# Two layers of graph attention and neighbour averaging: transposes in batches of four tiles, row sums on GpSimd, adjacency loaded by sub-tiles

## The chip, the cores and the metric

The program runs on one core of a Trainium2 chip. The metric is device time in microseconds (us); three executions of the kernel before gave 3222.23, 3222.39 and 3226.79 us, so the median is 3222.39. The engines are named as in the profile: PE is TensorE (PEld its weight loads), DVE is VectorE, ACT is ScalarE, POOL is GpSimd, SP is SyncE, which only issues DMAs here.

## The reference, cut to what matters

```python
# layer 0: eight heads of masked attention; n = 4096 rows, 64 columns a head
h = relu(layernorm(x))                       # x: 4096 x 512
q = h.reshape(n, 8, 64).transpose(1, 0, 2) * 64 ** -0.5
k, vv = (the same reshape of x2 and of v)
scores = einsum('hnd,hmd->hnm', q, k)
scores = where(adj > 0, scores, -9e15)       # adj: 4096 x 4096, int32
attn = softmax(scores, axis=-1)
x = x + einsum('hnm,hmd->hnd', attn, vv)
# layer 1: mean over at most the first 64 neighbours of each row, two linear maps
h = relu(layernorm(x))
keep = (adj > 0) & (cumsum(adj > 0, axis=1) <= 64)
xj = leaky_relu((keep @ h / max(count, 1)) @ W_nb.T + b_nb)
xi = leaky_relu(h @ W_line.T + b_line)
x = x + xi + where(count > 0, xj, 0)
```

## The kernel before, in words

Four parts run one after the other: `attention_inputs` (layernorm of x, the queries turned and written to HBM), `attention` (layer 0, three quarters of the time), `linear` and `neighbours` (layer 1). The change touches `attention`, and `attention_inputs` where that loads the first adjacency.

**Steps and cycles.** A step is one head's block of 256 query rows; there are 128 steps, 16 to a head, taken in pairs p of two. A step has four cycles (`CYCLES`), so there are 512 cycles, counted here from 0, and a pair has eight (k = 0 to 7). A cycle handles two tiles, m = 0 and 1. A tile is 32 query rows against all 4096 keys. It is laid out over 128 partitions as four ranges of 1024 keys: partition group r holds the 32 rows against keys of range r, 1024 f32 in a partition. Everything is f32.

**What each engine does in a cycle.** The work of one tile is spread over several cycles; `cycle_at(p, k, lag)` tells which earlier cycle an engine serves, and w is that cycle's number in its step.

- PE (`cycle`, line 390): the scores of the cycle's two tiles (line 386; matmuls of 64 rows by 32 columns that fill the array in eight pieces, into the PSUM tensor `ps`, one half per tile); then, for the two tiles of two cycles ago (`T_LAG`), four transposes of 128 x 128 (line 406, into `pt`), which turn the last 256 of each partition's 1024 columns; then, once in a step, the fold of a finished output (line 415); then a burst of 16 matmul instructions of probabilities times values for an older step (line 439, into `po`; four bursts to a step); then, once in a step, at lag `SUM_LAG` = 6, eight instructions that add and spread the row sums of a step (line 448, into `sums`).
- DVE (line 474): for each tile the masked scores, written to SBUF, with their row maximum (line 700, a custom operation; `cmax`); the 32 x 32 block transposes of the first 768 columns of each of the last cycle's tiles (line 496), and between these two the maximum over the four ranges (line 499, `top` from `laid`). Once in a step the reciprocal of the row sums (line 505). In the first 64 cycles it also turns adjacency into an additive bf16 mask, half a tile of 128 rows by 4096 in a cycle (`MaskSteps.convert`, line 148), last in the cycle.
- ACT (line 527): exp of the last cycle's two tiles with the row sums (line 539, `rsum`), then the copy of the four PE transposes from `pt` to SBUF (line 546); once in a step two small copies of the output (lines 531 and 553).
- POOL (line 646): four copies that lay the ranges' maxima side by side once the second masked tile is there (line 653, `laid`), and after DVE's reduction four copies that spread the negated maximum over the partitions (line 658, `nmax`), which the exp needs. In the first 64 cycles, behind every second cycle, also four DMA issues that bring one tile of 128 adjacency rows (`adjacency`, lines 629 and 139; the DMA turns int32 into bf16). There are two slots for adjacency, taken in turn; a tile's load waits until the tile two before it has been converted.
- SP issues the loads of queries and of stored masks, and the stores of masks and outputs.

**Order.** Each engine runs its own list in program order, and only semaphores tie them. The scores of a tile wait until DVE has read the tile before in the same half of `ps` (line 381); the masked scores wait for the scores; the reduction waits for `laid`; the block transposes and PE's transposes wait for exp. A load of adjacency tile t is issued behind cycle 2t - 6 and its two halves are converted at the ends of cycles 2t - 4 and 2t - 3; both conversions wait for all four DMAs of the tile (line 146).

## Time and profile before

| | us |
|---|---|
| median of three runs | 3222.39 |
| the profiled execution, its own time | 3224.99 |
| its span, first to last instruction | 3223.3 |
| PE busy | 3056.2 (95% of the span) |
| DVE busy | 2867.1 (89%) |
| ACT busy | 1921.3 (60%) |
| POOL busy | 898.5 (28%) |

Busy times are sums over an engine's instructions with overlaps counted once. Matmuls are pipelined and their ends are modelled, so start times are the safer reading on PE. `attention` lies between about 80 and 2460 us of the span; cycles 0 to 64, in which adjacency is converted, end near 445 us, and from there to 2438 us the cycles repeat. The times in a timeline row are the start and the length of a group of like instructions that run together; what stands in brackets is idle time of that engine ahead of it and what ended it.

### The profile page before, as it was taken

Reading aid. Unit: us, or ns where it says so; the run is one execution under the profiler, and the core shown is the slowest. Engines: PE = TensorE matmul, PEld = TensorE weight load, DVE = VectorE, ACT = ScalarE, POOL = GpSimd, SP = SyncE. Lnnn points to the kernel's source line nnn. Section 1 sums busy time; section 2 is a strip of 40 time slices with the busy share of each in tenths; the row PEclk is TensorE's granted clock in tenths of the full one; section 3 lists DMA queues with packets and bytes.
Section 4 is the critical chain, followed back from the end, with each engine's and each line's share of the span. In section 5 each row is a group of like instructions: output and inputs, shape, how many; then the busy total and the mean of one; then the engine's idle time right before and its main releaser. Section 6 shows DMA issues by size and latency. Waiting matters only on the chain. (4 is left out here: it accounts for less than half of the span.)

```text
span 3223.3 us, 90306 instructions
## 1 busy us (share of the span) xinstructions
PE 3056.2 (95%) x31488; PEld 1611.1 (50%) x31488; DVE 2867.1 (89%) x4696; ACT 1921.3 (60%) x3384; POOL 898.5 (28%) x4400
## 2 busy tenths in 40 slices
PE   3798899999999999999999999999997997899999
PEld 2243344444444444444444444444443443788887
DVE  5798899999999999999999999999995665899996
ACT  4455566666666666666666666666663222455554
POOL 1454533333333333233333333333331000111110
PEclk9899999999999999999999999999998998999999
DMA  8989954334433433343343334333332342888885
GB/s 266 228 199 199 198 189 155 130 129 146 142 132 125 158 131 134 123 156 129 130 156 130 130 130 156 130 131 132 131 126 63 104 115 75 169 182 180 179 182 123
DMA packets 312408, 477.54 MB, mean 148 GB/s; under 512 B 184400, under 2 KB 225360, under 8 KB 282448
## 3 DMA queue, kind: packets, MB, share of 16 engines
q1 hardware_dynamic: 280016, 389.61, 38.2%
q0 software_dynamic: 32128, 83.90, 13.3%
q8 instruction: 228, 3.74, 0.5%
q14 instruction: 36, 0.29, 0.0%
HBM read 406.32 MB, written 67.11 MB: 147 GB/s over the span
## 5 line engine op out<-in xcount | busy, mean ns | idle before, releaser
L539 ACT ACTIVATE pr<-pr,nmax 128x1024 f32<-128x1024 f32 x1024 | 1168.3, 1142 | 797.4 <-POOL nmax L658 797.4
L700 DVE CUSTOM_DVE_ANT_0 pr<-ps,mask 128x1024 f32<-128x1024 f32 x1024 | 1203.6, 1211 | 32.1 <-PE ps L386 20.6
L386 PE MATMUL ps<-k_st,q_st 64*32 64x512 f32 x16384 | 1025.5, 605 | 65.4 <-DVE cmax L700 42.0
L496 DVE STREAM_TRANSPOSE pr<-pr 128x768 f32<-128x768 f32 x1024 | 988.2, 965 | 2.3 <-ACT pr L539 2.2
L439 PE MATMUL po<-pr,v_st 128*64 128x256 f32 x6144 | 743.3, 384 | 4.1 <-DVE pr L496 4.1
L653 POOL COPY laid<-cmax 32x2 f32<-32x2 f32 x2048 | 358.8, 175 | 1297.8 <-DVE cmax L700 1224.5
L439 PEld LDWEIGHTS po<-pr,v_st 128*64 128x64 f32 x6144 | 408.5, 137 | 215.0 <-issue 45.2
L386 PEld LDWEIGHTS ps<-k_st,q_st 64*32 64x32 f32 x16384 | 251.1, 106 | 520.7 <-issue 517.9
L658 POOL COPY nmax<-top 32x2 f32<-32x2 f32 x2048 | 379.8, 185 | 241.3 <-DVE top L499 178.6
L406 PEld LDWEIGHTS pt<-ident,pr 128*128 128x128 f32 x2048 | 215.9, 141 | 437.8 <-issue 432.8
L1112 PE MATMUL p_o<-y_hi,keep_t 128*128 128x512 f32 x1024 | 401.2, 392 | 33.4 <-ACT keep_t L1070 33.4
L1112 PE MATMUL p_o<-y_lo,keep_t 128*128 128x512 f32 x1024 | 400.7, 391 | 0.0
L406 PE MATMUL pt<-ident,pr 128*128 128x128 f32 x2048 | 337.3, 287 | 2.0 <-ACT pt_sb L546 2.0
L1025 DVE TENSOR_TENSOR_SCAN keep<-edge 128x4096 bf16<-128x4096 bf16 x32 | 278.1, 8692 | 36.7 <-DMA turned<-keep 13.3
L546 ACT ACTIVATE pt_sb<-pt 128x512 f32<-128x512 f32 x512 | 293.5, 573 | 5.8 <-PE pt L406 5.8
L1070 ACT ACTIVATE keep_t<-turned 128x1024 fp32r<-128x1024 bf16 x128 | 136.0, 1063 | 205.4 <-PE p_o L1112 198.5
L439 PE MATMUL po<-pt_sb,v_st 128*64 128x256 f32 x2048 | 249.2, 385 | 0.0
L1091 POOL DMA_DIRECT2D weights<-mask_scr x128 | 70.3, 551 | 637.3 <-DVE keep L1033 365.7
L1112 PEld LDWEIGHTS p_o<-y_hi,keep_t 128*128 128x128 f32 x1024 | 193.9, 189 | 75.1 <-ACT keep_t L1070 34.6
L923 PE MATMUL pl<-weights,ht 128*128 128x512 f32 x512 | 229.0, 601 | 0.0
L1112 PEld LDWEIGHTS p_o<-y_lo,keep_t 128*128 128x128 f32 x1024 | 193.7, 189 | 40.4
L539 ACT ACTIVATION_READ_ACCUMULATOR pr<-pr,nmax 128x1 f32 x1024 | 190.9, 186 | 0.0
(74 smaller groups left out, 1561.6 us busy)
## 6 DMA issues: line engine op xcount, KB each, us to landing
mask<-mask_scr SPq DMA_DIRECT2D x224, 1024.0 KB, 5.0
weights<-in_adj POOLq DMA_DIRECT2D x128, 256.0 KB, 7.4
mask_scr<-mask SPq DMA_DIRECT2D x64, 512.0 KB, 6.5
weights<-mask_scr POOLq DMA_DIRECT2D x128, 256.0 KB, 6.1
q_st<-q_scr SPq DMA_DIRECT2D x256, 64.0 KB, 4.5
q_scr<-qt SPq DMA_DIRECT2D x32, 256.0 KB, 3.8
k_st<-in_x2t POOLq DMA_DIRECT2D x16, 512.0 KB, 7.4
v_st<-in_v POOLq DMA_DIRECT2D x8, 1024.0 KB, 10.9
```

What stands on the lines that cost most here:

```text
L386: last = pe.matmul(ps[QT * r:QT * r + QT, m, half, :], q_st[dims, a, QT * j:QT * j + QT], c.k_st[e][dims, r, :], start=True, stop=True)
L406: last = pe.matmul(pt[:, m, y, :], pr[a][:, 2 * w + m, XW + y * P:XW + (y + 1) * P], c.ident[:, :], is_transpose=True, start=True, stop=True)
L439: last = pe.matmul(po[half * DH:(half + 1) * DH, a, 0:ROWS], values[:, BK * w + x + half, :], moving, start=w == 0 and x == 0, stop=w == B ...
L496: dve.transpose(columns, columns).then_inc(s_xt, 1)
L539: act.activation(pr[a][:, j, :], pr[a][:, j, :], ACT.Exp, bias=nmax[:, (k - 1) % 2, m:m + 1], accum_out=rsum[:, a, j:j + 1]).then_inc(s_ex ...
L546: act.activation(pt_sb[:, a, 2 * w:2 * w + 2, :, :], pt[:, :, :, :], ACT.Copy).then_inc(s_pt, 1)
L653: last = pool.tensor_copy(laid[:, r, :], cmax[QT * r:QT * r + QT, k % 2, :])
L658: last = pool.tensor_copy(nmax[QT * r:QT * r + QT, k % 2, :], top[:, :])
L700: return dve.tensor_tensor_reduce(out=out, in0=scores, in1=mask, scale=1.0, scalar=LOWEST, op0=ALU.add, op1=ALU.max, accum_out=top)
L923: last = pe.matmul(dst[:, b, :], ht[:, b, k, :], weights[:, n, k, :], start=k == 0, stop=k == KB - 1)
L1025: dve.tensor_tensor_scan(keep[:, b, :], edge[b][:, :], edge[b][:, :], -float(KEEP), ALU.add, ALU.min).then_inc(s_seen, 1)
L1112: last = pe.matmul(p_o[:, i, :], keep_t[:, g % 2, m, :], y[:, G * g + m, :], start=(g == 0 and m == 0 and s == 0), stop=(g == NG - 1 and m ...
```

## The change

Three things are changed in `attention`.

1. PE's transposes are issued only where w is odd, for the four tiles of two cycles together (eight transposes instead of four), into `pt`, which has two PSUM banks instead of one; ACT copies the eight in one instruction. The bank comes from `sums`, which is gone.
2. The row sums are no longer added by PE matmuls. POOL lays the four ranges' sums side by side (four copies), adds them in two `tensor_tensor` instructions, each behind a wait for POOL's own result before it (`add_ranges`, once in a step, behind cycle 4s + 4), and a cycle later spreads them over the partitions with four copies (`spread_sums`). DVE's reciprocal reads the SBUF tensor `den`.
3. An adjacency load is half a tile, two DMAs of 32 whole rows each (a quarter of the tile's rows over all 128 partitions), issued behind every cycle instead of four DMAs behind every second. Half b of tile t waits for the conversion of half b of tile t - 2, has a semaphore of its own, and is issued behind cycle 2t - 8 + b; it is converted, as before, at the end of cycle 2t - 4 + b. In `first_pair` the order behind a cycle is `adjacency`, `add_ranges`, `spread_sums`.

```diff
--- before.py
+++ after.py
@@ -129,21 +129,21 @@
 
     def __init__(self, c, sem):
         self.c = c
-        self.s_adj = [sem(f"s_adj{b}") for b in range(2)]
+        self.s_adj = [[sem(f"s_adj{k}{b}") for b in range(2)] for k in range(2)]
         self.s_conv = sem("s_conv")
         self.s_mask = [[sem(f"s_mask{k}{b}") for b in range(2)] for k in range(MPP)]
 
-    def load(self, pool, adj, t, k):
-
-        for a in range(RANGES):
-            pool.dma_start(self.c.adj_raw[QT * a:QT * a + QT, k % 2, :].rearrange("i (j c) -> i j c", c=TW),
-                           adj[bass.ds(t * P, P), a * TW:(a + 1) * TW].rearrange("(j i) c -> i j c", i=QT))\
-                .then_inc(self.s_adj[k % 2], 16)
+    def load(self, pool, adj, t, k, b):
+
+        for j in range(TPB // 2 * b, TPB // 2 * b + TPB // 2):
+            pool.dma_start(self.c.adj_raw[:, k % 2, j * TW:(j + 1) * TW],
+                           adj[bass.ds(t * P + j * QT, QT), :].rearrange("i (a c) -> a i c", c=TW))\
+                .then_inc(self.s_adj[k % 2][b], 16)
 
     def convert(self, dve, p, k, b):
 
         cols = slice(b * (N // 2), (b + 1) * (N // 2))
-        dve.wait_ge(self.s_adj[k % 2], 16 * RANGES * (MPP // 2 * p + k // 2 + 1))
+        dve.wait_ge(self.s_adj[k % 2][b], 16 * (TPB // 2) * (MPP // 2 * p + k // 2 + 1))
         ge(dve, self.s_mask[k % MPP][b], 16 * (p + k // MPP))
         dve.tensor_scalar(self.c.mask[k % MPP][:, cols], self.c.adj_raw[:, k % 2, cols], 0, NEG,
                           ALU.is_le, ALU.mult).then_inc(self.s_conv, 1)
@@ -290,12 +290,14 @@
                 pool.affine_select(out=tile, in_=tile, compare_op=ALU.not_equal, fill=1.0,
                                    base=base, pattern=[[-1, width]], channel_multiplier=1).then_inc(c.s_ident, 1)
             pool.wait_ge(s_x[LG - 1], 16)
-            masks.load(pool, adj, 0, 0)
+            for b in range(2):
+                masks.load(pool, adj, 0, 0, b)
             for half in range(2):
                 pool.dma_start(c.k_st[0][half * DH:(half + 1) * DH], key_halves(x2t, slice(0, DH))[half])\
                     .then_inc(s_k0, 16)
             pool.dma_start(c.v_st[0][:, :, :], v[0]).then_inc(s_v0, 16)
-            masks.load(pool, adj, 1, 1)
+            for b in range(2):
+                masks.load(pool, adj, 1, 1, b)
             pool.wait_ge(s_k0, 32)
             pool.wait_ge(s_v0, 16)
 
@@ -340,17 +342,21 @@
+    laid_sums = sb("laid_sums", [QT, RANGES, TILES])
+    half_sums = sb("half_sums", [QT, 2, TILES])
+    whole_sums = sb("whole_sums", [QT, TILES])
+    den = sb("den", [P, RB])
 
     ps = psum("ps", [P, 2, 2, KW])
-    pt = psum("pt2", [P, 2, TB, P])
+    pt = psum("pt2", [P, 4, TB, P])
     po = psum("po", [P, 2, KW])
-    sums = psum("sums", [P, RB])
-
-    s_qk, s_msk, s_laid, s_top, s_max, s_exp, s_xt, s_t, s_pt, s_pv, s_o, s_sum, s_fold, s_rden, s_att = (
-        sem(f"s_{n}") for n in ("qk", "masked", "laid", "top", "max", "exp", "x_turned", "t", "pt", "pv",
+
+    s_qk, s_msk, s_laid, s_top, s_laid_sums, s_half_sums, s_whole_sums, s_max, s_exp, s_xt, s_t, s_pt, s_pv, s_o, s_sum, s_fold, s_rden, s_att = (
+        sem(f"s_{n}") for n in ("qk", "masked", "laid", "top", "laid_sums", "half_sums", "whole_sums",
+                                "max", "exp", "x_turned", "t", "pt", "pv",
                                 "o", "sum", "fold", "rden", "att"))
     s_q = [sem(f"s_q{a}") for a in range(2)]
     s_k = [sem(f"s_k{e}") for e in range(2)]
@@ -398,14 +404,14 @@
                     scores(2 * n, s, a, 2 * w, 0, e)
                     scores(2 * n + 1, s, a, 2 * w + 1, 1, e)
                 u, s, a, w, turning = cycle_at(p, k, T_LAG)
-                if turning:
+                if turning and w % 2 == 1:
                     pe.wait_ge(s_exp, 2 * u + 2)
-                    ge(pe, s_pt, u)
-                    for m in range(2):
+                    ge(pe, s_pt, u - 1)
+                    for m in range(4):
                         for y in range(TB):
-                            last = pe.matmul(pt[:, m, y, :], pr[a][:, 2 * w + m, XW + y * P:XW + (y + 1) * P],
+                            last = pe.matmul(pt[:, m, y, :], pr[a][:, 2 * w - 2 + m, XW + y * P:XW + (y + 1) * P],
                                              c.ident[:, :], is_transpose=True, start=True, stop=True)
-                    last.then_inc(s_t, 1)
+                    last.then_inc(s_t, 2)
                 u, s, a, w, done = cycle_at(p, k, O_LAG)
                 if done and w == 0:
                     pe.wait_ge(s_o, s + 1)
@@ -439,17 +445,6 @@
                             last = pe.matmul(po[half * DH:(half + 1) * DH, a, 0:ROWS], values[:, BK * w + x + half, :],
                                              moving, start=w == 0 and x == 0, stop=w == BURSTS - 1 and x == BK - 2)
                     last.then_inc(s_pv, 1)
-                _, s, a, w, summing = cycle_at(p, k, SUM_LAG)
-                if summing and w == 0:
-                    pe.wait_ge(s_exp, TILES * s + TILES)
-                    ge(pe, s_rden, s)
-                    for j in range(2):
-                        for half in range(2):
-                            last = pe.matmul(sums[half * DH:(half + 1) * DH, :],
-                                             c.side[:, QT * j:QT * j + DH],
-                                             rsum[:, a, :].rearrange("p (b j) -> p b j", j=TPB)[:, :, 2 * half + j],
-                                             start=j == 0, stop=j == 1)
-                    last.then_inc(s_sum, 1)
 
             for p in range(2):
                 for k in range(CPP):
@@ -502,7 +497,7 @@
                     if m == 0 and summed and w == 0:
                         dve.wait_ge(s_sum, s + 1)
                         ge(dve, s_att, s - 1)
-                        dve.reciprocal(rden[:, a, :], sums[:, :]).then_inc(s_rden, 1)
+                        dve.reciprocal(rden[:, a, :], den[:, :]).then_inc(s_rden, 1)
                 t = PRE_MASKS + k // 2
                 if converting and (not isinstance(p, int) or MPP * p + t < NB):
                     if not isinstance(p, int) or MPP * p + t >= MPP:
@@ -539,11 +534,11 @@
                         act.activation(pr[a][:, j, :], pr[a][:, j, :], ACT.Exp, bias=nmax[:, (k - 1) % 2, m:m + 1],
                                        accum_out=rsum[:, a, j:j + 1]).then_inc(s_exp, 1)
                 u, s, a, w, turning = cycle_at(p, k, T_LAG)
-                if turning:
+                if turning and w % 2 == 1:
                     act.wait_ge(s_t, u + 1)
-                    if w == 0:
+                    if w == 1:
                         ge(act, s_pv, BURSTS * (s - 2) + BURSTS)
-                    act.activation(pt_sb[:, a, 2 * w:2 * w + 2, :, :], pt[:, :, :, :], ACT.Copy).then_inc(s_pt, 1)
+                    act.activation(pt_sb[:, a, 2 * w - 2:2 * w + 2, :, :], pt[:, :, :, :], ACT.Copy).then_inc(s_pt, 2)
                 u, s, a, w, done = cycle_at(p, k, ATT_LAG)
                 if done and w == 0:
                     act.wait_ge(s_fold, s + 1)
@@ -626,11 +621,12 @@
 
         @block.gpsimd
         def _(pool):
-            def adjacency(t, k):
-
-                pool.wait_ge(masks.s_conv, 2 * (t - 1))
+            def adjacency(t, k, b):
+
+
+                pool.wait_ge(masks.s_conv, 2 * (t - 2) + b + 1)
                 passed(pool, s_pool_passed)
-                masks.load(pool, adj, t, k)
+                masks.load(pool, adj, t, k, b)
 
             def load_head(h, e):
 
@@ -658,23 +654,57 @@
                     last = pool.tensor_copy(nmax[QT * r:QT * r + QT, k % 2, :], top[:, :])
                 last.then_inc(s_max, 1)
 
+            def add_ranges(p, k):
+
+
+                _, s, a, w, there = cycle_at(p, k, CYCLES)
+                if there and w == 0:
+                    pool.wait_ge(s_exp, TILES * s + TILES)
+                    passed(pool, s_pool_passed)
+                    for r in range(RANGES):
+                        last = pool.tensor_copy(laid_sums[:, r, :], rsum[QT * r:QT * r + QT, a, :])
+                    last.then_inc(s_laid_sums, 1)
+                    pool.wait_ge(s_laid_sums, s + 1)
+                    passed(pool, s_pool_passed)
+                    pool.tensor_tensor(half_sums[:, :, :], laid_sums[:, 0:2, :], laid_sums[:, 2:4, :], ALU.add)\
+                        .then_inc(s_half_sums, 1)
+                    pool.wait_ge(s_half_sums, s + 1)
+                    passed(pool, s_pool_passed)
+                    pool.tensor_tensor(whole_sums[:, :], half_sums[:, 0, :], half_sums[:, 1, :], ALU.add)\
+                        .then_inc(s_whole_sums, 1)
+
+            def spread_sums(p, k):
+
+
+                _, s, a, w, there = cycle_at(p, k, CYCLES + 1)
+                if there and w == 0:
+                    pool.wait_ge(s_whole_sums, s + 1)
+                    ge(pool, s_rden, s)
+                    passed(pool, s_pool_passed)
+                    for j in range(TPB):
+                        last = pool.tensor_copy(den[QT * j:QT * j + QT, :],
+                                                whole_sums[:, :].rearrange("p (b j) -> p b j", j=TPB)[:, :, j])
+                    last.then_inc(s_sum, 1)
+
             def pair(p):
                 for k in range(CPP):
                     cycle(p, k)
-
-            def first_pair(p, count=MPP):
+                    add_ranges(p, k)
+                    spread_sums(p, k)
+
+            def first_pair(p):
 
                 for k in range(CPP):
                     cycle(p, k)
-                    if k % 2 == 0 and (not isinstance(p, int) or p > 0 or k > 0):
-                        m = (k - 2) // 2 % MPP
-                        q = p if k > 0 else p - 1
-                        t = MPP * q + PRE_MASKS + 2 + m
-                        if not isinstance(t, int) or t < NB:
-                            adjacency(t, PRE_MASKS + m)
+                    t = MPP * p + PRE_MASKS + 2 + k // 2
+                    if not isinstance(t, int) or t < NB:
+                        adjacency(t, PRE_MASKS + k // 2, k % 2)
+                    add_ranges(p, k)
+                    spread_sums(p, k)
 
             for t in range(PRE_MASKS, PRE_MASKS + 2):
-                adjacency(t, t)
+                for b in range(2):
+                    adjacency(t, t, b)
             load_head(1, 1)
             for p in range(2):
                 first_pair(p)
@@ -693,6 +723,9 @@
                 head(2 * g - 1, 2 * g, 0)
                 head(2 * g, 2 * g + 1, 1)
             head(H - 1, None, None)
+            for k in range(2):
+                add_ranges(PAIRS, k)
+                spread_sums(PAIRS, k)
 
 
 def masked(dve, out, scores, mask, top):
```

## Rows read from the trace of the kernel before

**Rows 1.** Stretches: length, busy PE, PEld, DVE, ACT, POOL, clock, DMA share, GB/s
```profile
120.00:440.00 320.00, 282.71 (x3256) 125.62 (x3248) 280.74 (x477) 177.36 (x336) 154.98 (x569) 0.95 0.89 205
1400.00:2000.00 600.00, 596.84 (x7515) 285.67 (x7515) 573.45 (x975) 409.35 (x774) 192.38 (x1078) 1.00 0.40 137
```

**Rows 2.** Timeline of PE over one step: start us, length us, instructions
```profile
1504.44 1.95 PE L386 MATMUL ps<-k_st,q_st 64*32 64x512 f32 x32
1506.32 0.66 PE L406 MATMUL pt<-ident,pr 128*128 128x128 f32 x4
1506.91 1.95 PE L439 MATMUL po<-pr,v_st 128*64 128x256 f32 x16
...
1508.96 1.95 PE L386 MATMUL ps<-k_st,q_st 64*32 64x512 f32 x32
1513.31 1.95 PE L386 MATMUL ps<-k_st,q_st 64*32 64x512 f32 x32
...
1522.22 1.09 PE L386 MATMUL ps<-k_st,q_st 64*32 64x512 f32 x16
```

**Rows 3.** Timeline of PE, cut off inside the transposes; then of PEld
```profile
1506.32 0.55 PE L406 MATMUL pt<-ident,pr 128*128 128x128 f32 x3
...
1504.90 0.15 PEld L386 LDWEIGHTS ps<-k_st,q_st 64*32 64x32 f32 x8 [0.28 <-issue]
```

**Rows 4.** Timeline of DVE while it is behind PE, cycles 82 to 90
```profile
522.70 1.17 DVE L700 CUSTOM_DVE_ANT_0 pr<-ps,mask 128x1024 f32<-128x1024 f32 x1
...
532.56 1.21 DVE L700 CUSTOM_DVE_ANT_0 pr<-ps,mask 128x1024 f32<-128x1024 f32 x1
533.70 0.96 DVE L496 STREAM_TRANSPOSE pr<-pr 128x768 f32<-128x768 f32 x1
534.80 0.15 DVE L499 TENSOR_REDUCE top<-laid 32x2 f32<-32x8 f32 x1
535.77 1.17 DVE L700 CUSTOM_DVE_ANT_0 pr<-ps,mask 128x1024 f32<-128x1024 f32 x1
...
557.63 1.17 DVE L700 CUSTOM_DVE_ANT_0 pr<-ps,mask 128x1024 f32<-128x1024 f32 x1
```

**Rows 5.** Timeline of POOL over one cycle of the repeating stretch
```profile
1508.33 0.82 POOL L653 COPY laid<-cmax 32x2 f32<-32x2 f32 x4 [2.57 <-DVE cmax L700]
1509.51 0.83 POOL L658 COPY nmax<-top 32x2 f32<-32x2 f32 x4 [0.35 <-DVE top L499]
1512.86 0.82 POOL L653 COPY laid<-cmax 32x2 f32<-32x2 f32 x4 [2.52 <-DVE cmax L700]
```

**Rows 6.** POOL's groups, 0 to 10 us: busy us, mean ns | idle before
```profile
L290 POOL TENSOR_SCALAR_AFFINE_SELECT side<-side 128x32 f32<-128x32 f32 x12 | 2.5, 212 | 1.7
L280 POOL TENSOR_SCALAR_AFFINE_SELECT ident<-ident 128x128 f32<-128x128 f32 x1 | 0.3, 287 | 0.2 <-POOL ident L278 0.2
```

**Rows 7.** Group of ACT's copies from `pt`, 1400 to 2000 us
```profile
L546 ACT ACTIVATE pt_sb<-pt 128x512 f32<-128x512 f32 x134 | 76.8, 573 | 0.7 <-PE pt L406 0.7
```

**Rows 8.** Groups of instructions, 120 to 440 us; DMA issues of the page
```profile
L700 DVE CUSTOM_DVE_ANT_0 pr<-ps,mask 128x1024 f32<-128x1024 f32 x117 | 137.7, 1209 | 1.5 <-PE ps L386 1.5
L148 DVE TENSOR_SCALAR mask<-weights 128x2048 bf16<-128x2048 bf16 x55 | 36.4, 661 | 28.5 <-DMA weights<-in_adj 21.0 <-issue 7.5
...
weights<-in_adj POOLq DMA_DIRECT2D x128, 256.0 KB, 7.4
```

**Rows 9.** Timeline of POOL in the converting stretch
```profile
280.60 2.33 POOL L139 DMA_DIRECT2D weights<-in_adj  x4 [0.18 <-issue]
...
284.60 1.35 POOL L658 COPY nmax<-top 32x2 f32<-32x2 f32 x4 [0.35 <-DVE top L499]
288.35 0.82 POOL L653 COPY laid<-cmax 32x2 f32<-32x2 f32 x4 [2.40 <-DVE cmax L700]
```

**Rows 10.** Timeline of DVE, the end of cycle 30
```profile
289.29 0.95 DVE L496 STREAM_TRANSPOSE pr<-pr 128x768 f32<-128x768 f32 x1
293.23 0.70 DVE L148 TENSOR_SCALAR mask<-weights 128x2048 bf16<-128x2048 bf16 x1 [2.99 <-DMA weights<-in_adj]
```

## What the change will do to the time

> **What bounds the kernel now.** I read the stretches of `attention` first, then PE's and DVE's timelines over one step, then DVE where it is late, then POOL.
>
> In the repeating stretch PE is busy 596.84 of 600 us and DVE 573.45 [rows 1]; busy shares don't say which of two nearly full engines sets the pace, start times do. PE's score groups start at 1504.44, 1508.96, 1513.31 and, two cycles on, 1522.22 [rows 2]: a step takes 17.78 us. A plain cycle takes 4.35, the one with the row sums 4.52, the one with the fold the rest. PE starts one group where the last one ends, so PE sets this pace, and what leaves its list shortens the step.
>
> How far? After a stall DVE is behind PE and catches up; then its own pace shows. Eight cycles, two steps, take it from 522.70 to 557.63 [rows 4]: 17.46 us a step. That is only 0.32 under PE's 17.78, and it is the next bound. It has POOL in it: the reduction starts 1.10 after the block transposes do, which last 0.96, because it waits for `laid` [rows 4].
>
> In the converting stretch neither is full: PE 282.71 and DVE 280.74 of 320 us, with the DMA engines at a share of 0.89 [rows 1]. There are 117 masked tiles in it, 58.5 cycles of 5.47 us, and DVE stood 28.5 us before its conversions, mostly for adjacency DMAs [rows 8], up to 2.99 us at a time [rows 10].
>
> The sum is made against the profiled execution, 3224.99 us (span 3223.3, so 1.7 around it); that is 2.6 above the median of 3222.39, and I take 2.6 off at the end.
>
> **Row sums off PE.** Eight instructions a step go. The cycle that has them is 4.52 long, the plain one 4.35 [rows 2]: 0.17 us a step.
>
> **Transposes in fours of tiles.** Of the last two transposes each adds 0.11: three take 0.55, four 0.66 [rows 2, 3]. All four occupy PE from 1506.32 to 1506.91, 0.59 us [rows 2]. A cycle that has eight grows by 4 x 0.11 = 0.44; a cycle that has none loses 0.59, if the values' matmuls then start where the transposes did. A group of eight score instructions takes 0.15 + 0.28 = 0.43 [rows 3]; the four groups from 1504.44, at 0.43 to 0.46, would let the next work in at about 1506.18, and it comes at 1506.32. So changing from the scores' shape to another costs about 0.14, which the values' matmuls may pay too (loss 0.59) or not (0.73). Saved in two cycles: 0.15 to 0.29; in a step 0.30 to 0.58. If the change of shape costs more towards the 64-column weights, the saving could be nothing. I take 0.30, since every change of shape that PE makes here leaves such a gap. The Trainium skill, "TensorEngine Tiling (Array Packing)", Key Properties, says that changing the tiling mode, and not only the tile, drains TensorE. By that rule the values' matmuls pay, and 0.30 is the number; the trace agrees, with the 0.14 ahead of the transposes.
>
> PE's step would be 17.78 - 0.17 - 0.30 = 17.31 us (17.0 to 17.6), under DVE's 17.46 at the value I take. A long cycle (4.79) after a short one (3.76) costs nothing: the scores of a tile only need DVE to have left that half of `ps`, and DVE's first masked operation of 1.17 us [rows 4] ends 1.7 us before PE now comes back to it.
>
> ACT's copy of two tiles is 0.573 us [rows 7]. For four I take 1.05, at most 1.15, every second cycle; exp waits for `nmax` more than 1 us a cycle, and the copy fits there. The bank is free again long before the next eight transposes, two cycles later. At 1.15 nothing changes; were the copy 2 us, exp would be late by about 0.3 every second cycle.
>
> **POOL's new work, repeating stretch.** Count from the start of DVE's reduction. `nmax` copies start 0.32 later and last 0.83 [rows 5], so they end at 1.15. `laid` of the next cycle is due when DVE's second masked operation is over: from the reduction 0.97 to the first masked operation [rows 4], 1.12 to the second, 1.14 to its end, 0.08 for the accumulator, and POOL's copies start about 0.16 after: 3.47. In between, once a step, `add_ranges` has four copies (0.82), 0.17 for a wait on its own result, an addition T, 0.17, an addition T. It ends at 1.15 + 0.83 + 0.34 + 2T = 2.32 + 2T. There is no row of an addition on POOL. The lower bound is a `laid` copy, 0.82 for four with 0.215 from one to the next, so 0.18 [rows 5]; above it stand 0.212 for 128 x 32 and 0.287 for 128 x 128 [rows 6]. The operands here are 32 x 16 and 32 x 8 f32, nearest to the first two, so T = 0.2, and the end is 2.7, 0.75 us early. At 0.287 it is still 0.6 early. It would be late from T = 0.57. `spread_sums` is 0.13 + 0.82 behind `nmax` and ends at 2.1. So the additions are hidden in POOL's wait for DVE (2.52 to 2.57 us [rows 5]). The reciprocal needs the sums a cycle later; it does not wait. The Trainium skill, "GPSIMD Engine Reference", Elementwise side-by-side cycle accounting, gives 4497 ns for such an addition over 2048 elements a partition, 2.2 ns an element; my estimate from it is some 35 ns above the dispatch for 16 elements, and the sum would be the same.
>
> **Repeating stretch, sum.** The step falls to the larger of 17.31 and 17.46: 0.32 saved. From 445 to 2438 us there are 447 cycles, 111.8 steps: 35.8 us. Where POOL now stalls DVE at a head's load or a loop's end, PE took up part of it, which a late DVE can't; where PE stalls, DVE now has cover. I set these against each other. 36 us.
>
> **Converting stretch.** The old load of tile t goes out behind cycle 2t - 6 and is needed at the end of 2t - 4: two cycles, of which the issue takes 2.33 us [rows 9] and the landing 7.4 after each issue [rows 8]. The new one has four cycles, 19 us or more. DVE's 28.5 us of waiting for it should go. The new DMAs are as large (a quarter tile each) but write 128 partitions instead of 32; no row shows that shape, and a landing of up to 16 us would still be in time. What is late next? First the DMA engines: at a share of 0.89 and 5.47 us a cycle they work 4.87 us a cycle, so they allow at best about 4.9. DVE's own cycle with a conversion: 17.46 / 4 + 0.57 = 4.93. Both leave room from 5.47.
>
> Second POOL. The fourth `nmax` copy is held up by DVE's conversion: the four last 1.35 instead of 0.83 [rows 5, 9]. The new load waits for that same conversion, to 1.65 after the reduction, then two DMAs of 0.58 [rows 9] with 0.25 to 0.74 ahead of them: it ends at 3.1 to 3.6. `laid` is due at 288.35 - 284.60 + 0.32 = 4.07 [rows 9]. A cycle with only the load is in time. In the cycle with `add_ranges`, 0.82 + 0.34 + 0.4 = 1.56 come on top: 4.6 to 5.2, late by 0.6 to 1.1. In the one with `spread_sums`, 0.82: 3.9 to 4.4, late by up to 0.35. DVE waits for it, so 0.6 to 1.45 a step; I take 1.0. A step then takes 4 x 4.93 + 1.0 = 20.7 against 4 x 5.47 = 21.9: 1.2 saved, over 14 steps 17 us; the first two steps are held by DMAs of many kinds at once and I count nothing there. Bounds: nothing, if the DMA engines can't be driven closer to full; 30 us, if POOL is not late.
>
> **Sum.** 3224.99 - 36 - 17 = 3172 for an execution like the profiled one; less 2.6: 3169.5. I say 3171.
>
> **The rivals.**
> 1. PE stays the bound: leaving the scores' shape for the values costs as much as the transposes' own changes, so batching saves nothing. For it: no row shows that change of shape. Against it: the gap ahead of the transposes is no longer than one weight load. The step is 17.61: 19 us, with 17 from converting: 3187.
> 2. Converting gains nothing: POOL's additions and copies behind two DMAs take back what the earlier load gives, or the DMA engines are the limit, already at 0.89. The step elsewhere still gains: 3187.
> 3. POOL is in time in the converting stretch as well, and loads are never waited for: 3224.99 - 36 - 30 - 2.6 = 3156.
> 4. Slower: POOL's additions are dear, and `laid`, which DVE waits for in each cycle, comes late once a step. From T = 0.57 it is late by 2T - 1.14, and from T = 0.73 the gain of 0.32 is gone. At T = 0.9 it is 0.66 a step: 74 us over 111.8 steps, against 36 gained, and converting gains only 17 - 16 x 1.4, about -5: 3222.4 + 38 + 5 = 3265. For it: the slack was already nothing on the `laid` side and no addition has run on POOL. Against it: every POOL row of such a size is under 0.3.
>
> **How the numbers follow.** Forecast 0.52; rival 1 0.12; rival 2 0.16; rival 3 0.09; rival 4 0.11. The forecast's own spread is 3162 to 3180 (additional 0.15 of PE either way doesn't matter, POOL's lateness does). The range for 8 in 10 reaches over rivals 1 to 3: 3152 to 3200. A measurement tells 0.2%, 6.4 us, from no change: faster 0.85, since all but rival 4 lie 30 us under the median or more and I leave 0.04 for a small sum of misses; same 0.04; slower 0.11.
>
> **What would show it.** Score groups about 17.46 us a step apart with PE showing waits for DVE's masked operation, and DVE back to back: the forecast; PE back to back at 17.6: rival 1. Values' matmuls that start 1.9 us after the scores in cycles without transposes: the 0.59. Additions on POOL near 0.2, `laid` never the last releaser by more than the 0.14 of now: their cover holds; idle time before the reduction, over 1 us a step after 445 us: rival 4. In the converting stretch no DVE wait for adjacency, and POOL late behind `add_ranges` by 0.6 to 1.1: the forecast; still waits for DMAs at a share near 1: rival 2. The prediction is wrong if the time is above 3200, or below 3152.

## The result and the profile after

| | before | after |
|---|---|---|
| median of four runs each, us | 3223.23 | 3198.81 (3195.12 to 3201.11) |
| ratio, 95% interval | | 0.9906 (0.9882 to 0.9929) |
| profiled execution, us | 3224.99 | 3198.23 (span 3196.5) |

The change made the kernel 24.4 us faster by the medians, 26.8 by the profiled executions. The forecast was 51.4 under its median, 3171 in a range of 3152 to 3200: the time is inside, 1.2 us from the upper end, with one of the four executions at 3201.11, so that it is inside owes something to luck. Half the gain is missing. (The ratio's interval stands for 23 to 38 us, so the difference of the medians is at its lower end. What follows is read from one profiled execution of each kernel.)

Where it went shows when both traces are cut by DVE's first masked operation of a cycle:

| part of the span, us | before | after | difference | forecast |
|---|---|---|---|---|
| cycles 0 to 8 | 46.5 | 52.1 | +5.6 | 0 |
| cycles 8 to 64 (converting) | 308.7 | 300.6 | -8.1 | -17 |
| cycles 64 to 511 (repeating) | 1999.5 | 1969.9 | -29.6 | -36 |
| after cycle 511, the same code | 784.9 | 790.3 | +5.4 | 0 |

The last part is between 783.9 and 798.3 in the profiled executions below, and the change has nothing in it, so I give the 5.4 no cause.

The same two stretches of the kernel after, the columns as in [rows 1]:

```profile
120.00:440.00 320.00, 277.44 (x3200) 120.92 (x3208) 285.04 (x490) 176.15 (x308) 204.46 (x730) 0.96 0.96 209
1400.00:2000.00 600.00, 594.70 (x7323) 274.39 (x7304) 573.47 (x983) 405.32 (x711) 259.42 (x1431) 0.99 0.40 137
```

While adjacency is converted, POOL is busy 204 us instead of 155 and the DMA share rose from 0.89 to 0.96, yet DVE is busy only 4 us more. Elsewhere PE has 192 instructions fewer in 600 us, which agrees with a faster step and fewer instructions in it; what sets the pace must again be read from start times. PE over one step, against [rows 2]:

```profile
1486.37 1.95 PE L392 MATMUL ps<-k_st,q_st 64*32 64x512 f32 x32
1488.25 1.09 PE L412 MATMUL pt<-ident,pr 128*128 128x128 f32 x8
1489.27 1.95 PE L445 MATMUL po<-pr,v_st 128*64 128x256 f32 x16
1491.15 1.95 PE L392 MATMUL ps<-k_st,q_st 64*32 64x512 f32 x32
1493.03 1.95 PE L445 MATMUL po<-pt_sb,v_st 128*64 128x256 f32 x16
1494.90 2.16 PE L392 MATMUL ps<-k_st,q_st 64*32 64x512 f32 x32
1496.99 1.09 PE L412 MATMUL pt<-ident,pr 128*128 128x128 f32 x8
...
1503.88 1.95 PE L392 MATMUL ps<-k_st,q_st 64*32 64x512 f32 x32
```

The step is 1503.88 - 1486.37 = 17.51 us. The short cycle is 1494.90 - 1491.15 = 3.75, the long one 4.78 (forecast 3.76 and 4.79). In a cycle without transposes the values' matmuls start 1.88 after the scores, where the transposes start in the others. And the third group of scores takes 2.16 instead of 1.95: there, I take it, PE waits for DVE to leave its half of `ps`; DVE's second masked operation in that stretch ends 0.9 us after the group begins, when its second half is due. DVE in that step:

```profile
1497.85 1.19 DVE L733 CUSTOM_DVE_ANT_0 pr<-ps,mask 128x1024 f32<-128x1024 f32 x1
1498.97 0.08 DVE L733 DVE_READ_ACCUMULATOR2_ANT cmax<- 128x1 f32 x1
1498.97 1.22 DVE L733 CUSTOM_DVE_ANT_0 pr<-ps,mask 128x1024 f32<-128x1024 f32 x1
1500.12 0.08 DVE L733 DVE_READ_ACCUMULATOR2_ANT cmax<- 128x1 f32 x1
1500.12 0.97 DVE L491 STREAM_TRANSPOSE pr<-pr 128x768 f32<-128x768 f32 x1
1501.23 0.15 DVE L494 TENSOR_REDUCE top<-laid 32x2 f32<-32x8 f32 x1
```

It has no idle bracket anywhere, and its reduction starts 1.11 behind the block transposes, as in [rows 4]. DVE's path, with POOL's `laid` copies in it, is now the bound; e7 and e9 below test that. POOL beside it, against [rows 5]:

```profile
1479.65 0.84 POOL L654 COPY nmax<-top 32x2 f32<-32x2 f32 x4 [0.35 <-DVE top L494]
1480.55 0.85 POOL L665 COPY laid_sums<-rsum 32x8 f32<-32x8 f32 x4
1481.58 0.21 POOL L669 TENSOR_TENSOR half_sums<-laid_sums 32x16 f32<-32x16 f32 x1 [0.18 <-POOL laid_sums L665]
1481.97 0.19 POOL L673 TENSOR_TENSOR whole_sums<-half_sums 32x8 f32<-32x8 f32 x1 [0.18 <-POOL half_sums L669]
1482.81 0.83 POOL L649 COPY laid<-cmax 32x2 f32<-32x2 f32 x4 [0.65 <-DVE cmax L733]
```

The additions take 0.21 and 0.19 us, and behind them POOL still waits 0.65 us for DVE. In the converting stretch the groups are, against [rows 8]:

```profile
L139 POOL DMA_DIRECT2D weights<-in_adj x104 | 70.0, 676 | 51.4 <-DVE mask L148 48.9 <-issue 2.3
L148 DVE TENSOR_SCALAR mask<-weights 128x2048 bf16<-128x2048 bf16 x55 | 35.4, 643 | 0.0
L494 DVE TENSOR_REDUCE top<-laid 32x2 f32<-32x8 f32 x60 | 8.9, 148 | 33.4 <-POOL laid L649 29.3
```

DVE's 28.5 us of waiting for adjacency are gone, and 33.4 us ahead of the reduction have come in their place. POOL's timeline there, against [rows 9], shows who is late:

```profile
225.82 1.39 POOL L654 COPY nmax<-top 32x2 f32<-32x2 f32 x4 [0.35 <-DVE top L494]
227.91 1.33 POOL L139 DMA_DIRECT2D weights<-in_adj  x2 [0.71 <-DVE mask L148]
229.29 0.85 POOL L665 COPY laid_sums<-rsum 32x8 f32<-32x8 f32 x4
...
230.91 0.83 POOL L649 COPY laid<-cmax 32x2 f32<-32x2 f32 x4
...
234.11 1.38 POOL L139 DMA_DIRECT2D weights<-in_adj  x2 [0.68 <-DVE mask L148]
235.53 0.84 POOL L685 COPY den<-whole_sums 32x2 f32<-32x2 f32 x4
236.43 0.83 POOL L649 COPY laid<-cmax 32x2 f32<-32x2 f32 x4
```

`laid` starts at 230.91 without a wait; DVE had its maxima ready at 229.4. The same wait from DVE's side:

```profile
226.50 0.65 DVE L148 TENSOR_SCALAR mask<-weights 128x2048 bf16<-128x2048 bf16 x1
...
229.36 0.08 DVE L733 DVE_READ_ACCUMULATOR2_ANT cmax<- 128x1 f32 x1
...
231.77 0.15 DVE L494 TENSOR_REDUCE top<-laid 32x2 f32<-32x8 f32 x1 [1.44 <-POOL laid L649]
...
237.29 0.15 DVE L494 TENSOR_REDUCE top<-laid 32x2 f32<-32x8 f32 x1 [0.73 <-POOL laid L649]
```

### The profile page after: what moved, and what is told of

Its sections match the earlier page's. It is cut to its first block and busy times, and to the rows that moved or that the text cites. A ratio compares the mean times of both kernels' runs of the same rounds, so it can differ in the third digit from the quotient of the medians.

```text
span 3196.5 us, 89498 instructions
## 1 busy us (share of the span) xinstructions
PE 3014.4 (94%) x30464; PEld 1557.2 (49%) x30464; DVE 2846.2 (89%) x4696; ACT 1895.4 (59%) x3128; POOL 1165.1 (36%) x5680
## 5 line engine op out<-in xcount | busy, mean ns | idle before, releaser
L392 PE MATMUL ps<-k_st,q_st 64*32 64x512 f32 x16384 | 1040.0, 605 | 73.7 <-DVE cmax L733 53.2
L392 PEld LDWEIGHTS ps<-k_st,q_st 64*32 64x32 f32 x16384 | 241.6, 106 | 601.0 <-issue 600.4
L654 POOL COPY nmax<-top 32x2 f32<-32x2 f32 x2048 | 389.5, 190 | 242.9 <-DVE top L494 180.2
L412 PEld LDWEIGHTS pt<-ident,pr 128*128 128x128 f32 x2048 | 222.5, 142 | 223.1 <-issue 204.4
L1058 DVE TENSOR_TENSOR_SCAN keep<-edge 128x4096 bf16<-128x4096 bf16 x32 | 278.1, 8691 | 41.4 <-DMA turned<-keep 15.3
L412 PE MATMUL pt<-ident,pr 128*128 128x128 f32 x2048 | 283.4, 282 | 3.2 <-ACT pr L534 3.2
L541 ACT ACTIVATE pt_sb<-pt 128x1024 f32<-128x1024 f32 x256 | 256.5, 1002 | 2.1 <-PE pt L412 2.1
L445 PEld LDWEIGHTS po<-pt_sb,v_st 128*64 128x64 f32 x2048 | 135.9, 136 | 166.0 <-ACT pt_sb L541 90.5
```

The lines of the kernel that those rows point to most:

```text
L392: last = pe.matmul(ps[QT * r:QT * r + QT, m, half, :], q_st[dims, a, QT * j:QT * j + QT], c.k_st[e][dims, r, :], start=True, stop=True)
L412: last = pe.matmul(pt[:, m, y, :], pr[a][:, 2 * w - 2 + m, XW + y * P:XW + (y + 1) * P], c.ident[:, :], is_transpose=True, start=True, sto ...
L445: last = pe.matmul(po[half * DH:(half + 1) * DH, a, 0:ROWS], values[:, BK * w + x + half, :], moving, start=w == 0 and x == 0, stop=w == B ...
L541: act.activation(pt_sb[:, a, 2 * w - 2:2 * w + 2, :, :], pt[:, :, :, :], ACT.Copy).then_inc(s_pt, 2)
L654: last = pool.tensor_copy(nmax[QT * r:QT * r + QT, k % 2, :], top[:, :])
L1058: dve.tensor_tensor_scan(keep[:, b, :], edge[b][:, :], edge[b][:, :], -float(KEEP), ALU.add, ALU.min).then_inc(s_seen, 1)
```

## The experiments

The kernel before, run beside them, had medians of 3224.57 (e1 to e4), 3225.70 (e5 to e8) and 3226.50 (e9, e10). "Converting" is cycles 8 to 64, "repeating" cycles 66 to 511, both of the profiled execution (before: 308.7 and 1989.2; after: 300.6 and 1961.1), "step" the undisturbed step, the mean of two that follow each other (before 17.78, after 17.49: 17.42 and 17.56 in turn).

| | median us | ratio (95%) | 0 to 8 | converting | repeating | step |
|---|---|---|---|---|---|---|
| e1_sums_only | 3215.00 | 0.9976 (0.9966, 0.9986) | 46.5 | 309.4 | 1979.8 | 17.60 |
| e2_adj_only | 3200.40 | 0.9926 (0.9909, 0.9942) | 51.4 | 280.7 | 1985.8 | 17.78 |
| e3_no_adj | 3197.43 | 0.9927 (0.9909, 0.9945) | 46.1 | 310.9 | 1959.5 | 17.47 |
| e4_no_adds | 3181.68 | 0.9870 (0.9853, 0.9886) | 52.2 | 280.0 | 1969.5 | 17.55 |
| e5_later | 3183.82 | 0.9860 (0.9841, 0.9879) | 52.3 | 285.3 | 1961.3 | 17.48 |
| e6_order | 3192.87 | 0.9886 (0.9866, 0.9907) | 50.4 | 293.7 | 1957.2 | 17.47 |
| e7_three | 3168.21 | 0.9815 (0.9786, 0.9845) | 51.4 | 291.8 | 1937.4 | 17.30 |
| e8_three_later | 3149.52 | 0.9751 (0.9732, 0.9770) | 48.2 | 276.2 | 1937.5 | 17.30 |
| e9_three_before | 3221.17 | 0.9979 (0.9968, 0.9990) | 45.4 | 306.8 | 1988.7 | 17.78 |
| e10_shape32 | 3161.36 | 0.9789 (0.9766, 0.9812) | 46.2 | 293.5 | 1938.7 | 17.30 |

### One part at a time

**e1_sums_only**: the kernel before with part 2 of the change alone; transposes and adjacency are those of before.

```diff
# against the kernel before
-    sums = psum("sums", [P, RB])
+    den = sb("den", [P, RB])
...
-                        dve.reciprocal(rden[:, a, :], sums[:, :]).then_inc(s_rden, 1)
+                        dve.reciprocal(rden[:, a, :], den[:, :]).then_inc(s_rden, 1)
```

> The row sums go to GpSimd; transposes stay two tiles a cycle and adjacency is loaded as before. My theory: in the repeating stretch VectorE's own pace of 17.49 us a step bounds the changed kernel, and TensorE's list without the sums is 17.78 - 0.17 = 17.61, so here TensorE still bounds: a step 17.60 to 17.61, against 17.49 in the changed kernel. Rival (batching is what gains, the sums' removal is taken back by GpSimd's copies): 17.75 or more. In the converting stretch the additions and copies on GpSimd stand ahead of or behind four DMA issues: DVE waits for laid by about 1 us in the cycle that has both. Time about 3205 to 3212.

The step is 17.60: 0.18 for the sums, so 0.11 of the 0.29 is left for batching together with DVE as the next bound. The time missed: 3215, above 3212. The repeating stretch takes 21.6 us more than its steady steps (the kernel before: 11.1), with cycles 255 and 383, where loops begin anew, at 11.7 and 11.9 us (the kernel before: 7.9 and 6.4). Why they are longer here stays open.

**e2_adj_only**: the kernel before with part 3 alone.

```diff
# against the kernel before
-            masks.load(pool, adj, 0, 0)
+            for b in range(2):
+                masks.load(pool, adj, 0, 0, b)
...
-    def load(self, pool, adj, t, k):
+    def load(self, pool, adj, t, k, b):
...
```

> Only the adjacency loads change: half a tile behind every cycle; row sums on TensorE and transposes as before. My theory: what took back the gain in the converting stretch is GpSimd's lateness behind the additions (29.3 us of VectorE waiting for laid from 120 to 440 us in the changed kernel), not the DMA engines. Without the additions VectorE waits neither for adjacency nor for laid, a cycle is 4.93 to 5.0, and cycles 8 to 64 take 278 to 285 us instead of 308.7 before and 300.6 in the changed kernel; the start up to cycle 8 keeps its loss of 5 us. Rival (the DMA engines are the bound, with three packets of 4 bytes to each data packet now): 300 us. Repeating stretch 17.78 a step. Time 3200 to 3206 by the theory, 3218 by the rival.

Converting falls by 28.0 us and the start loses 4.9. Its stretch from 120 to 440 us, and DVE's group there:

```profile
120.00:440.00 320.00, 302.27 (x3548) 133.94 (x3556) 304.57 (x520) 190.65 (x361) 181.60 (x615) 0.98 0.99 218
L148 DVE TENSOR_SCALAR mask<-weights 128x2048 bf16<-128x2048 bf16 x56 | 36.1, 644 | 8.0 <-issue 8.0
```

DVE is 305 us busy of 320. The DMA engines are driven to a share of 0.99 here, so 0.89 was not their limit, and the earlier load is worth what the prediction's rival 3 gave it, as long as POOL has no sums to add.

**e3_no_adj**: the kernel after with part 3 taken back.

```diff
# against the kernel after
-    def load(self, pool, adj, t, k, b):
+    def load(self, pool, adj, t, k):
...
-        dve.wait_ge(self.s_adj[k % 2][b], 16 * (TPB // 2) * (MPP // 2 * p + k // 2 + 1))
+        dve.wait_ge(self.s_adj[k % 2], 16 * RANGES * (MPP // 2 * p + k // 2 + 1))
```

> The changed kernel with the old adjacency loads (four DMAs behind every second cycle). My theory: the repeating stretch is that of the changed kernel, 17.49 a step; the converting stretch has both the waits for adjacency and lateness of laid behind the additions in the cycles where the DMA issues stand ahead of them, so cycles 8 to 64 take 308 to 315 us; the start up to cycle 8 takes 46.5 us again. Time about 3198 to 3206, so that the adjacency change is worth 0 to 8 us in the changed kernel. Rival (the new loads gave nothing): 3193.

The median is 3197.43, the kernel after 3198.81, and the two ratios' intervals lie over each other. The time was expected at 3198 or above and is a little under. In the changed kernel the adjacency's part gains 10.3 us in the converting stretch and gives 6.0 back at the start; alone (e2) it is worth 0.74%, 24 us. The parts don't add up, because parts 2 and 3 spend POOL's time in the same cycles, as the next run shows.

### Who makes POOL late

**e4_no_adds**: the kernel after without `add_ranges` and `spread_sums`. The reciprocal becomes a copy of two of the unadded sums, and DVE waits for the exps ahead of it instead of for the sums.

```diff
# against the kernel after
-                    add_ranges(p, k)
-                    spread_sums(p, k)
...
-                        dve.reciprocal(rden[:, a, :], den[:, :]).then_inc(s_rden, 1)
+                        dve.tensor_copy(rden[:, a, :], rsum[:, a, 0:RB]).then_inc(s_rden, 1)
```

> The changed kernel without the adding on GpSimd: the ten copies and additions of a step are left out and the reciprocal is a copy of two of the sums, so the output is not the reference's. My theory: VectorE's pace in the repeating stretch is its own and stays at 17.45 to 17.49; the converting stretch loses the wait for laid, cycles 8 to 64 take 278 to 285 us. Time 3170 to 3182. Rival (GpSimd's additions slow VectorE in the repeating stretch, through the shared port or late laid): 17.3 a step or less there, 20 us more.

Converting takes 280.0: POOL's new work costs the 20.6 us between that and 300.6. The step is 17.55, no shorter than with the additions, so outside the converting stretch they are hidden, and rival 4 falls. It is 0.06 longer because of what stands in for the reciprocal: that copy starts 0.18 and 0.20 us behind the reduction in alternate steps, the reciprocal of the kernel after 0.09 and 0.17, which is 0.06 less on the mean. The same POOL cycle as above:

```profile
227.33 1.33 POOL L139 DMA_DIRECT2D weights<-in_adj  x2 [0.69 <-DVE mask L148]
229.04 0.83 POOL L649 COPY laid<-cmax 32x2 f32<-32x2 f32 x4 [0.39 <-DVE cmax L726]
```

With the load alone POOL is in time with 0.39 us to spare. `add_ranges` brings 229.29 to 230.91, 1.62 us, which leaves it 1.2 late; DVE's bracket says 1.44 where it says 0.15 in a cycle in time.

**e5_later**: each load goes out one cycle later, so that it waits for the conversion of the cycle before and not for the one that DVE does now.

```diff
# against the kernel after
-                    t = MPP * p + PRE_MASKS + 2 + k // 2
-                    if not isinstance(t, int) or t < NB:
-                        adjacency(t, PRE_MASKS + k // 2, k % 2)
+                    half = k + 2 * MPP - 1
+                    t = MPP * p + half // 2
+                    if not isinstance(t, int) or PRE_MASKS + 2 <= t < NB:
+                        adjacency(t, half // 2, half % 2)
```

> The changed kernel with each adjacency half loaded behind the cycle after (2t - 7 + b), so that GpSimd's wait for the conversion is over when it gets there. My theory: GpSimd is late in the converting stretch because the issue begins 0.72 us after the conversion it waits for, then 1.33 for two DMAs, then the adding; with the wait gone the DMAs follow the nmax copies at once. VectorE's wait for laid falls from 1.3 and 0.7 us in a step to about 0.6 and 0; cycles 8 to 64 take 285 to 290 us instead of 300.6. Lead of a load is three cycles, 15 us, still enough. Rival (the adding itself, 1.6 us, is what is late): 297 or more. Repeating stretch 17.49 a step. Time 3182 to 3190.

285.3: of the 20.6 us, 15.3 come from POOL's standing at a conversion that is just under way. What is left is one cycle in four, the one with the additions, of 5.46 instead of 4.94 (e4). The price is a lead of three cycles for each load instead of four.

**e6_order**: `add_ranges` and `spread_sums` ahead of the load.

```diff
# against the kernel after
-                    if not isinstance(t, int) or t < NB:
-                        adjacency(t, PRE_MASKS + k // 2, k % 2)
                     add_ranges(p, k)
                     spread_sums(p, k)
+                    if not isinstance(t, int) or t < NB:
+                        adjacency(t, PRE_MASKS + k // 2, k % 2)
```

> The changed kernel with the adding and spreading of the sums ahead of the adjacency issue behind a cycle, instead of after it. My theory: the adding then runs in the time in which GpSimd would wait for the conversion; lateness falls to 1.0 and 0.3 us a step instead of 1.3 and 0.7; cycles 8 to 64 take 290 to 294 us. Rival (order doesn't matter, GpSimd has too much to do in the cycle): 300. Time 3187 to 3192.

293.7: the cycle with `spread_sums` is at 5.00, no longer late, since its copies now fit into the wait for the conversion; the one with the additions stays at 6.19 (after: 6.22), where I had expected it to fall by 0.3; the time, 3192.87, is just above the 3187 to 3192 that I gave.

### DVE's path

**e7_three**: the first range's maxima stay where DVE writes them, and POOL lays three ranges beside them instead of four.

```diff
# against the kernel after
-    cmax = sb("cmax", [P, 2, 2])
-    laid = sb("laid", [QT, RANGES, 2])
+    cmax = sb("cmax", [P, 2, RANGES, 2])
...
-                for r in range(RANGES):
-                    last = pool.tensor_copy(laid[:, r, :], cmax[QT * r:QT * r + QT, k % 2, :])
+                for r in range(1, RANGES):
+                    last = pool.tensor_copy(cmax[0:QT, k % 2, r, :], cmax[QT * r:QT * r + QT, k % 2, 0, :])
```

> The changed kernel with three laid copies instead of four: the maxima of range 0 stay where VectorE writes them and the reduction reads cmax. My theory: VectorE's pace is its own work and the 0.14 us a cycle in which it waits for laid; the fourth copy is 0.215 us, so that wait goes, VectorE's step falls to about 16.95, and TensorE bounds again at 17.30 (17.78 - 0.17 - 0.30). Repeating stretch 17.30 to 17.33 a step, 111 x 0.17 = 19 us less; cycles 8 to 64 less by 0.14 to 0.2 a cycle, 8 to 12 us. Time 3167 to 3175. Rival (VectorE's instructions alone make 17.4): 3190.

The step is 17.30. DVE, then PE, in one step:

```profile
1508.25 0.97 DVE L490 STREAM_TRANSPOSE pr<-pr 128x768 f32<-128x768 f32 x1
1509.14 0.14 DVE L493 TENSOR_REDUCE top<-cmax 32x2 f32<-32x8 f32 x1
...
1518.96 1.22 DVE L732 CUSTOM_DVE_ANT_0 pr<-ps,mask 128x1024 f32<-128x1024 f32 x1 [0.39 <-PE ps L391]
```

```profile
1504.07 1.95 PE L391 MATMUL ps<-k_st,q_st 64*32 64x512 f32 x32
1505.95 1.09 PE L411 MATMUL pt<-ident,pr 128*128 128x128 f32 x8
...
1521.37 1.09 PE L391 MATMUL ps<-k_st,q_st 64*32 64x512 f32 x16
```

The reduction starts 0.89 behind the block transposes instead of 1.11, DVE now waits 0.39 for PE once a step, and PE runs back to back: 1521.37 - 1504.07 = 17.30, its own length, forecast as 17.31. So DVE's path held the changed kernel, and it was the wait for POOL's fourth `laid` copy that made it the longer one.

**e9_three_before**: the same edit in the kernel before (the diff is that of e7_three).

> The kernel before with three laid copies instead of four and nothing else. My theory: before, TensorE sets the pace of the repeating stretch at 17.78 us a step and VectorE has slack behind it, so the shorter path through GpSimd gives nothing there (17.78), and only the converting stretch, where VectorE's own cycle counts, gains 0.2 a cycle in part, 3 to 10 us. Time 3214 to 3221. Rival (VectorE's path was a bound of its own all along, and the three copies of e7 would have given their 24 us without the change as well): a step of 17.6 or less and 3200.

The step stays at 17.78 and the time falls by 0.2%: before the change the same saving on DVE is worth nothing in the step, because PE held it. Converting gains 1.9 us, less than the 3 to 10 expected: DVE's waits for adjacency from 120 to 440 us grow from 28.5 to 38.6 us and take most of it back.

**e8_three_later**: e7_three and e5_later together (the two diffs above).

> Both: three laid copies, and each adjacency half loaded a cycle later. By the theory the two add up: cycles 8 to 64 take 275 to 282 us, the repeating stretch is 17.30 to 17.33 a step: 3150 to 3162 us.

3149.52 us, 0.9751 of the time before and well under the kernel after: this version beats both. In the converting stretch the load is issued right behind `nmax`, and in a cycle without sums POOL then waits for DVE again:

```profile
227.93 0.83 POOL L653 COPY nmax<-top 32x2 f32<-32x2 f32 x4 [0.35 <-DVE top L493]
228.80 1.43 POOL L139 DMA_DIRECT2D weights<-in_adj  x2
231.77 0.61 POOL L648 COPY cmax<-cmax 32x2 f32<-32x2 f32 x3 [1.54 <-DVE cmax L733]
```

Two things are left in it: the cycle with the additions mostly takes 5.30 instead of 4.72, and with a lead of three cycles four conversions from 120 to 440 us wait for their load again, 2.6 us in all.

### The shape of the load

**e10_shape32**: e8_three_later, with each half loaded by four DMAs of 32 partitions, as before the change, not two of 128.

```diff
# against e8_three_later
-        for j in range(TPB // 2 * b, TPB // 2 * b + TPB // 2):
-            pool.dma_start(self.c.adj_raw[:, k % 2, j * TW:(j + 1) * TW],
-                           adj[bass.ds(t * P + j * QT, QT), :].rearrange("i (a c) -> a i c", c=TW))\
+        for a in range(RANGES):
+            pool.dma_start(self.c.adj_raw[QT * a:QT * a + QT, k % 2, b * (N // 2):(b + 1) * (N // 2)]
+                           .rearrange("i (j c) -> i j c", c=TW),
+                           adj[bass.ds(t * P + b * (P // 2), P // 2), a * TW:(a + 1) * TW]
+                           .rearrange("(j i) c -> i j c", i=QT)).then_inc(self.s_adj[k % 2][b], 16)
```

> The kernel of e8 (three laid copies, loads a cycle later) with the half tile brought by four DMAs of 32 partitions, each with two segments a partition, as in the shape of before, instead of two DMAs over 128 partitions. If the 128-partition shape is what makes packets of 4 bytes (three to a data packet) and the late first landing, those packets fall under one in two, the start up to cycle 8 goes back from 48 to 52 towards 46.5. Against it: four issues of 0.58 are 1.0 us more a cycle on GpSimd, so cycles 8 to 64 get longer, 290 to 300 us instead of 276. If the start stays long, it is the finer loads' issue time and not their packets.

The packets of the pages, first of the kernel after, then of this one:

```profile
q0 software_dynamic: 81280, 84.10, 14.3%
weights<-in_adj POOLq DMA_DIRECT2D x128, 256.0 KB, 9.6
```

```profile
q0 software_dynamic: 34176, 83.91, 13.5%
weights<-in_adj POOLq DMA_DIRECT2D x256, 128.0 KB, 5.3
```

The bytes are the same, the packets are not. The kernel before has 32128 packets on this queue, so the shape of 128 partitions brings 49152 more, all under 512 B, three to each of the 16384 that carry data. Without them the DMA share from 120 to 440 us is 0.91, not 0.98, though in part because the stretch goes slower (211 GB/s against 221 in e8), and the start is at 46.2 again, 2.0 under e8. But POOL has twice the DMAs to issue, at 542 ns each, and is late for DVE by 26.4 us in that stretch:

```profile
L139 POOL DMA_DIRECT2D weights<-in_adj x205 | 109.3, 542 | 4.6 <-issue 2.6
L494 DVE TENSOR_REDUCE top<-cmax 32x2 f32<-32x8 f32 x62 | 8.9, 143 | 26.4 <-POOL cmax L649 26.4
```

**Not tried**: the transposes in fours alone, with the sums left on PE. `pt` takes the bank of `sums`, and the sums could only go into a bank that another engine reads meanwhile. What batching saves is therefore known only as PE's step with both parts, 17.78 - 17.30 = 0.48, less the 0.18 of e1.

## Why the prediction was partly right

**Sums off PE**, forecast 0.17 a step: 17.78 to 17.60 in e1, right.

**Batching**, forecast 0.30 a step on PE and a floor of 17.31: 0.48 - 0.18 = 0.30, and the floor is 17.30 (e7). The cost of 0.14 for leaving the scores' shape, which no row of before showed, is there: the values' matmuls start 1.88 us behind the scores. The Trainium skill, "TensorEngine Tiling (Array Packing)", Key Properties, speaks of a drain at a change of mode; the trace agrees, with 1.88 here against the 1.74 that four groups of weight loads would allow by the prediction's sum. Rival 1 falls: batching saves 0.30, not nothing.

**DVE is the next bound**, forecast 17.46: right in kind, 17.49 in size; e7 and e9 show it from both sides. 0.03 over 111 steps is 3.4 us that the forecast counted and the kernel didn't get. In e3 and e6 the step is 17.47, so I can't tie the 0.03 to one edit.

**Stalls of loops and head loads "set against each other"**: this step failed by 4 us. The repeating stretch takes 11.1 us more than its steady steps before, and 15.2 after. Three things make the difference. The kernel before wins back about 1.1 us after each of three stalls (it begins within the stalled step, and the next three take 17.40, 17.53 and 17.53 or 17.43 instead of 17.78, DVE's own pace), 3.4 in all; the kernel after wins back nothing (17.47, 17.56, 17.43, its usual steps). That is the loss that the prediction named and then left out of the sum. Against it, a stall of 2.6 us in cycle 80 is gone. It is there in the four runs with the old loads in the old order (before, e1, e3, e9) and in none of the eight others, e10 with the old shape among them, so it belongs to the order of the loads and not to their shape. The rest, some 3.4 us, is that the four stalls which both kernels have (cycles 192, 255, 320 and 383) are longer after, 15.2 against 11.8 us together; why, I didn't test. With cycles 64 and 65, which gain 1.5: 111 x 0.29 - 4.1 + 1.5 = 29.6, the row of the first table.

**POOL's additions**, forecast T = 0.2, hidden with 0.75 us to spare: 0.21 and 0.19, 0.65 us to spare; in the repeating stretch POOL waits for DVE ahead of `laid` behind them too, and e4 without them has no shorter step. Right.

**ACT's copy of four**, 1.05 forecast: 1.00 (the group of L541), hidden.

**Converting, "POOL late 1.0 a step"**: this is the term that was mis-sized. The mechanism was as forecast: DVE's waits for adjacency went to 0.0, the additions and `spread_sums` make `laid` late, and e4 without them runs the stretch at 280.0, as rival 3's 30 us would have it. But DVE is late by 1.3 behind the additions and by 0.6 behind `spread_sums`, 1.9 in a steady step, where the bounds were 0.6 to 1.45. From the start of the reduction (225.50 and 231.77) the two loads are issued by 3.74 and 3.72, and I had 3.1 to 3.6: 0.7 us pass each time between the last `nmax` copy and the first DMA, the upper end of what I allowed, and the two DMAs last 1.33 to 1.38, not 1.16. I took the middle of a range whose upper end was too low. Over the whole stretch, whose first and last steps have less of it, POOL's sums cost (300.6 - 280.0) / 14 = 1.5 a step, 0.5 more than counted: 6.6 us. A further 3.9 are due to the floor, 280.0 where I had 56 x 4.93 = 276.1; and 2.1 come back, since the 14 steps were 22.05 long before and not 21.9. 17 - 6.6 - 3.9 + 2.1 = 8.6, measured 8.1.

**"I count nothing there" for the start**: failed, +5.6 us. The first conversion waits 3.64 us for its DMA where it waited 0.55 (+3.1), that of cycle 4 stands 7.47 instead of 6.00 (+1.5), and in cycles 5 and 6 POOL is already late behind the sums (+1.6); cycle 2 gives 0.6 back. Kernel before, then after:

```profile
88.31 0.69 DVE L148 TENSOR_SCALAR mask<-weights 128x2048 bf16<-128x2048 bf16 x1 [0.55 <-DMA weights<-in_adj]
...
114.69 0.69 DVE L148 TENSOR_SCALAR mask<-weights 128x2048 bf16<-128x2048 bf16 x1 [6.00 <-issue]
```

```profile
91.39 0.69 DVE L148 TENSOR_SCALAR mask<-weights 128x2048 bf16<-128x2048 bf16 x1 [3.64 <-DMA weights<-in_adj]
...
118.69 0.69 DVE L148 TENSOR_SCALAR mask<-weights 128x2048 bf16<-128x2048 bf16 x1 [7.47 <-issue]
...
123.86 0.15 DVE L494 TENSOR_REDUCE top<-laid 32x2 f32<-32x8 f32 x1 [1.30 <-POOL laid L649]
...
129.23 0.15 DVE L494 TENSOR_REDUCE top<-laid 32x2 f32<-32x8 f32 x1 [0.58 <-POOL laid L649]
```

I had put aside the unknown shape because "a landing of up to 16 us would still be in time". That holds where a load goes out four cycles ahead, and not at the start, where many other transfers are in flight. The five runs with the old shape start in 45.4 to 46.5 us, the seven with the new one in 48.2 to 52.3. e10 has the new order with the old shape: its cycle 0 takes 6.00 us, with no wait for the first load, where e8's takes 8.02 and waits 3.50. So the first wait is the shape's; of the 7.47 in cycle 4 the trace names no releaser, and it spreads from 6.98 to 9.26 over the runs with the new shape, 5.86 to 6.45 with the old.

Together: -29.6 - 8.1 + 5.6 + 5.4 = -26.7, the difference of the spans. Of the 26 us that the forecast of 53 had too much, 6 are from the repeating stretch, 9 from converting, 6 from the start and 5 from the part without a change. Rival 2 (converting gains nothing, 3187) is nearer to the time than the forecast: over cycles 0 to 64 the change gained 2.5 us. Its first reason (POOL takes back what the earlier load gives) is the true one; its second, a limit of the DMA engines at 0.89, is refuted by e2's 0.99.

## What to carry to other kernels

Before work goes to an idle engine, count what that engine does in each kind of cycle, not on the average: POOL was 28% busy, and its new 2.5 us a step (1.6 to add, 0.8 to spread) was free in the 448 repeating cycles and cost 20 us in the 56 in which a wait for DVE and two DMA issues stood ahead of it. Two changes that spend the same engine's slack don't add: alone the earlier load was worth 24 us, on top of the sums and batching nothing that could be measured. And an issue that waits for something which another engine is just doing should go out one round later, if the buffers allow it: that alone gave 15 us.

## What the runs showed of the hardware

**A DMA that casts and writes 128 partitions with one 2 KB run each is dearer than one of 32 partitions with four.** At the same 256 KB it takes 0.67 us to issue (e2; 0.68 in the kernel after) instead of 0.56 (before and e3), and it brings three small packets for each that carries data. It lands 9.6 us after its issue instead of 7.4, but the order of the loads changed with it, so that part is not shown to be the shape's. Issues are half as many for e8's load as for e10's, and that was worth more than the packets cost: converting 276.2 against 293.5, the start 48.2 against 46.2.

**POOL pays for DVE's conversion twice.** That the fourth `nmax` copy is held up was known from [rows 5, 9]: the four take 1.35 instead of 0.83, and in the trace the fourth by itself takes 0.69 instead of 0.18 (at 285.25, with a conversion of 0.64 from 285.26). The Trainium skill, "SBUF — State Buffer", Terms, tells of a port pair that the two engines hold in turn, each for a whole instruction; the trace agrees. What I had not expected is that 0.7 us more pass between the conversion's end and the first DMA that waited for it (0.76 above, from 226.50 + 0.65 to 227.91, and 0.72 to 0.74 in the three cycles behind it), though POOL did nothing else; a load that finds its wait fulfilled, as in e8, follows the copies within 0.04. What POOL does in the 0.7 no run shows.
